# First layer of a graph network: other places for the pick matmuls and for ScalarE's small steps

### What does this kernel compute?

```python
# N = 6250 nodes, D = 128, E = 200000 edges sorted by dst, 8 edge types, 4 node types
# first layer
neigh_sum = segment_sum(x[src], dst); deg = segment_sum(1, dst)
mean = where(deg > 0, neigh_sum / max(deg, 1), x)
x1 = layernorm(x + relu(concat([x, mean]) @ W.T + b))
# second layer
Q, K, V = type_matmul(x1, W_Q | W_K | W_V, node_type)
k_t = type_matmul(K[src], W_edge, edge_type)
attn = sparse_softmax(sum(Q[dst] * k_t) / sqrt(D) * mu[edge_type], dst)
out = layernorm(x1 + segment_sum(V[src] * attn, dst))
```

### Which lines change?

The places of the 18 picks among the 49 slot sums become a list written out instead of every 2.7 places. TensorE's wait for the first group of one-hot matrices of the next tile moves from the last place of an iteration to place 2 of the next one, since the first pick moves from place 0 to place 3. On ScalarE the copy of the high keys moves from behind copy 11 to behind copy 12, the copy of the transposed x from 11 to 13, that of the transposed mean from 13 to 14, and the square root (`deviation`) from behind copy 16 to behind copy 17, the last. Under the old formula the places are 0, 3, 6, 9, 11, 14, 17, 20, 22, 25, 28, 30, 33, 36, 39, 41, 44, 47.

```diff
-            PICK_AT = [-(-c * TILES // GCOLS) for c in range(GCOLS)]
+            PICK_AT = [3, 4, 7, 10, 14, 17, 18, 19, 22, 24, 25, 28, 29, 31, 33, 37, 42, 44]
             RUN_AT = (2, 23)
             HOT_AT = [PICK_AT[q * BATCH] - 1 for q in range(1, BATCHES)]
 ...
-                    if i + 2 < ND and h == TILES - 1:
-                        wait_hot(i + 2, 0)
+                    if 0 < i < ND - 1 and h == 2:
+                        wait_hot(i + 1, 0)
                     slot_sum(i, h)
 ...
-                    if late and c == 11:
+                    if late and c == 12:
                         copy_high(late)
-                    if early and c == 11:
+                    if early and c == 13:
                         copy_x(early)
-                    if early and c == 13:
+                    if early and c == 14:
                         copy_mean(early)
-                    if early and c == 16:
+                    if early and c == GCOLS - 1:
                         deviation(early)
```

### Where does the old version spend its time?

How to read it: one execution, slowest core, us unless ns; L and a number is a source line. 1 busy time by engine, 2 the same in 40 slices (tenths; PEclk the granted TensorE clock), 3 DMA queues, 4 the chain that set the end, 5 groups by cost and what they waited for, 6 DMA issues and landing times.

```text
span 3011.0 us, 38408 instructions
## 1 busy us (share of the span) xinstructions
PE 2385.2 (79%) x13802; PEld 1833.9 (61%) x13802; DVE 1535.5 (51%) x4730; ACT 1164.9 (39%) x2057; POOL 2230.9 (74%) x2302
## 2 busy tenths in 40 slices
PE   2799999999999677777777777777777777777777
PEld 1566777777777455655565556555655566555655
DVE  8788888888888333333333333333333333333334
ACT  5455565666666233223232333232323332322223
POOL 6877777777777377777777777777777777777774
PEclk8899999999999788888888888888888888888888
DMA  7255555555555434434444444444443444344432
GB/s 183 68 151 151 163 165 160 158 158 156 158 166 160 137 115 117 117 113 117 116 117 114 117 117 117 113 116 116 117 117 115 116 116 116 113 117 117 117 114 72
DMA packets 256960, 384.03 MB, mean 128 GB/s; under 512 B 100640, under 2 KB 189003, under 8 KB 250625
## 3 DMA queue, kind: packets, MB, share of 16 engines
q0 software_dynamic: 108112, 273.13, 32.8%
q1 hardware_dynamic: 146833, 107.53, 11.4%
q10 hardware_dynamic: 1824, 0.92, 0.1%
HBM read 304.30 MB, written 77.13 MB: 127 GB/s over the span
## 4 chain that ended last, share of the span: by engine, by line
POOL 51%; issue 18%; PE 18%; DVE 11%; ACT 1%; DMA 0%; POOLq 0%; DVEq 0%; SPq 0%
POOL ring L722 49%; PE banks L777 7%; PE banks L803 3%; PE banks L769 2%; PE banks L850 2%; DVE more_belongs L1414 2%; PE banks L855 1%; DVE sums L1382 1%; PE banks L862 1%; DVE sums L1383 1%; POOL ring L717 1%; DVE run_sums L1425 1%; PE banks L792 1%; ACT picks L1138 1%; DVE ring L1429 0%
## 5 line engine op out<-in xcount | busy, mean ns | idle before, releaser
L722 POOL DMA_INDIRECT ring<-kv_table,src_n x1563 | 1479.6, 947 | 476.2 <-issue 476.2
L1005 PE MATMUL banks<-identf,ring 128*128 128x128 f32 x1568 | 293.2, 349 | 485.4 <-DMA ring<-kv_table,src_n 483.8
L1661 DVE COPY sums<-banks 128x512 f32<-128x512 f32 x392 | 261.0, 689 | 719.1 <-PE banks L1021 717.1
L777 PE MATMUL banks<-sums,picks 128*126 128x385 bf16 x2401 | 579.2, 329 | 28.6 <-ACT picks L1138 20.2
L717 POOL DMA_INDIRECT ring<-x_part_rows,work x462 | 470.0, 1017 | 142.8 <-issue 140.5
L1138 ACT ACTIVATE picks<-banks 128x343 bf16<-128x343 f32 x882 | 437.9, 512 | 324.0 <-PE banks L769 296.2
L1005 PEld LDWEIGHTS banks<-identf,ring 128*128 128x128 f32 x1568 | 241.8, 182 | 508.5 <-DMA ring<-kv_table,src_n 506.7
L1219 ACT ACTIVATE work<-banks,negmax 128x2048 f32<-128x2048 f32 x98 | 192.8, 1968 | 793.7 <-DVE negmax L1607 793.7
L1227 ACT ACTIVATE work<-banks 128x512 f32<-128x512 f32 x392 | 223.3, 596 | 571.5 <-PE banks L1005 558.4
L1604 DVE TENSOR_REDUCE largest<-banks 128x1 f32<-128x2048 f32 x98 | 224.6, 2292 | 359.9 <-PE banks L992 359.9
L777 PEld LDWEIGHTS banks<-sums,picks 128*126 128x126 bf16 x2401 | 315.5, 136 | 143.9 <-ACT picks L1138 37.8
(11 more groups left out here) (260 smaller groups left out, 2251.8 us busy)
## 6 DMA issues: line engine op xcount, KB each, us to landing
kv_table<-ring SPq DMA_DIRECT2D x48, 1024.0 KB
ring<-kv_table,src_n POOLq DMA_INDIRECT x1563, 2.7
sums<-x_typed SPq DMA_DIRECT2D x99, 128.0 KB, 2.8
x_typed<-work SPq DMA_DIRECT2D x49, 256.0 KB, 2.8
ring<-x_part_rows,work POOLq DMA_INDIRECT x462
x_part_rows<-sums SPq DMA_DIRECT2D x7, 675.5 KB, 6.6
src_n<-x_part_rows,work POOLq DMA_INDIRECT x224
sums<-x_rows SPq DMA_DIRECT2D x51, 64.0 KB, 2.8
```

Source lines behind the costliest of these rows:

```text
L722: pool.indirect_dma_start(kv_ring[u][:, j, :], None, table, bass.IndirectOffsetOnAxis(ap=of, axis=0)).then_inc(l1_rows[2 * u + j // RUN], 16)
L777: mm = pe.matmul(bank[2 + i % 2][0:SLOTS, 0:3 * D + 1], picked[:, i % 2, h, 0:SLOTS], x_parts[:, h, 0:3 * D + 1], start=(h == 0), stop=(h ...
L1005: tr = pe.transpose(bank[KEY_BANK[g]][:, j * P:(j + 1) * P], kv_ring[k.u][:, g * 4 + j, 0:D], identf[:, :])
L1661: dve.tensor_copy(prob[:, g * 4:(g + 1) * 4, :].rearrange("p a b -> p (a b)"), bank[PROB_BANK[g]]).then_inc(prob_copied, 1)
```

### How fast was the old version?

| what | value |
|---|---|
| median of 3 runs | 3013.97 us (3013.04 to 3014.75) |
| the profiled execution's own time / its span | 3012.87 us / 3011.0 us |
| busy over the span: PE, DVE, ACT, POOL | 79%, 51%, 39%, 74% |
| busy in 400 to 600 us: PE, DVE, ACT, POOL | 195.44, 172.76, 120.91, 153.57 of 200 us |
| granted TensorE clock in 400 to 600 us | 1.00 |

### Faster or slower?

Change in run time: +0.70%.

The changed kernel takes 3034.07 us (median of 8 runs, 3030.28 to 3036.72) beside 3013.2 us for the kernel before (median of 8 runs, 3010.8 to 3014.91). The ratio is 1.0070, with a 95% interval of 1.0059 to 1.0081: slower by 21 us. Slower had been forecast, but with 3024 us and a range up to 3030 us; the loss is twice the predicted one.

The account below looks back on a forecast made before the run. It took the first layer's TensorE-VectorE loop, 1.06 + 11.82 + 0.12 + 5.36 = 18.36 us, as the bound; growth of 0.20 to 0.30 us over some 45 iterations adds 9 to 13 us, giving 3024 us, range 3004 to 3030 us.

Parts of the forecast that it names:

- The freed wait is worth nothing: Head of each first-layer iteration: TensorE's 0.41 us wait behind ScalarE's last pick copy only becomes a wait for VectorE.
- Two more picks cost 0.30 us, less some slack: Places 16 to 27: six picks instead of four add 0.30 us; up to 0.1 us slack leaves 0.20 to 0.30 us.
- VectorE's chain stays 11.82 us: First-layer loop: VectorE's copy of the low-key product to the end of the typed products, counted as 11.82 us.
- The rival: First layer: TensorE sets the pace, 0.41 us kept in 45 iterations, 18 us, 2996 us; chance of over 0.2% faster 0.2.

### Why was the prediction right in direction and wrong in size?

**The main cause.** The first layer's period is set by a loop that goes through two engines: low-key product on TensorE (the keys times the weights of four edge types, L862), VectorE's copy of it and everything in VectorE's program order up to the typed products (the rows split by node type, L1471), key projection on TensorE (L850), and TensorE's work from there to the next low-key product. The change put six picks where four had been in that last stretch, and that costs 0.28 us in each iteration, 13 of the 21 us over some 45 iterations. VectorE's part of the loop also grew, by 0.2 us, which makes the other 8 to 9 us. With the changed kernel's ScalarE order mended by one place in both, six picks there gave a period of 18.64 us (ratio to the kernel before 1.0036) and four gave 18.36 us (ratio 0.9997). Dense picks alone, put into the otherwise untouched kernel before, made it slower by a ratio of 1.0052 (1.0036 to 1.0069).

**The freed wait is worth nothing: right.** The prediction said that TensorE's wait behind the square root at the head of an iteration would only turn into a wait for VectorE. With ScalarE's square root moved behind its last pick copy and nothing else, 0.29 us of that wait went and the time stayed (ratio 1.0003, period 18.36 us). In the changed kernel the wait is gone altogether and TensorE waits instead on VectorE's sums, three places ahead of the key projection: 0.21 us marked in the period from 594.70 us, at most 0.3 us in the others.

**Two more picks cost 0.30 us, less some slack: nearly right.** The time from the end of the typed products to the low-key product grew from 0.12 + 5.36 = 5.48 us to 0.06 + 5.71 = 5.77 us, by 0.29 us. The prediction subtracted up to 0.1 us of the 0.12 us between typed products and key projection as slack, and that was wrong. With the root alone moved, the key projection starts 0.06 us after the typed products, but its eight matmuls take 1.16 us instead of 1.09 us, and the two cancel: the same 5.48 us.

**VectorE's chain stays 11.82 us: this step failed.** The prediction took the time from VectorE's copy to the end of the typed products as fixed, since its operations are the same. It grew to 12.0 us in most iterations, 0.2 us per period, and that term makes the loss 21 us and not 12 us: (18.84 - 18.35) x 34 periods is 17 us in the steady part, and the rest comes in the first nine and the last iterations. Two things were overlooked. First, the copy of the transposed x comes two pick copies later on ScalarE, so that the transpose of the mean waits for it (L822, 0.3 us), the first product comes 0.13 us later after the low-key product, and VectorE's bias add (L1451) starts 0.08 us later after its copy of the low keys. Second, VectorE's one-hot compares (L1383) usually take 0.30 us, but some take longer. The bias add and two of the compares, in the kernel before and then, at the same places of VectorE's order, in the changed kernel:

```profile
591.01 0.27 DVE L1451 TENSOR_TENSOR ring<-banks,bias_b 128x128 f32<-128x128 f32 x1
...
592.59 0.30 DVE L1383 TENSOR_SCALAR sums<-iota_k,keys_g 128x344 bf16<-128x344 bf16 x1
...
595.03 0.39 DVE L1383 TENSOR_SCALAR sums<-iota_k,keys_g 128x344 bf16<-128x344 bf16 x1
```

```profile
600.75 0.29 DVE L1451 TENSOR_TENSOR ring<-banks,bias_b 128x128 f32<-128x128 f32 x1
...
602.35 0.48 DVE L1383 TENSOR_SCALAR sums<-iota_k,keys_g 128x344 bf16<-128x344 bf16 x1
...
604.96 0.30 DVE L1383 TENSOR_SCALAR sums<-iota_k,keys_g 128x344 bf16<-128x344 bf16 x1
```

In the mean of the 34 periods the compare ahead of the normalised rows takes 0.46 us instead of 0.30 us, and the one at 604.96 takes 0.32 us instead of 0.38 us. With the 0.08 us of the bias add, 0.08 + 0.16 - 0.07 = 0.17 us, this is nearly all of the 0.19 us by which the typed products start later. Over 0.38 us were 15 of 630 compares from 330 to 970 us before (none over 0.40 us) and 125 of 610 after (121 over 0.40 us). Of 128 compares of the changed kernel that began 0.5 to 0.7 us after the start of a GpSimd gather call, 125 were such slow ones, and of the other 482 none; the slow ones ended 0.9 to 1.1 us after that start.

In the changed kernel, the copy of x put back by one place restored 11.81 us and took 0.20 us off the period. But the late copy is neither needed for the longer chain nor enough for it. In the kernel before with only the picks moved, ScalarE's order was untouched and the first product was early, and the chain still took 12.02 us in most periods, with 152 of 612 compares slow. In the changed kernel with only two picks taken out of the stretch, the copy and the first product stayed as late and the bias add started as late, and the chain took 11.84 us in 24 of 34 periods. Nor does the number of slow compares decide: 100 of 615 were slow with the copy of x put back, at 11.81 us. What differs in the traces is where in the chain they fall. That a meeting with gathers sets most of the extra 0.2 us is read from the timing of the slow compares; no run took the gathers away, so it stays open how it divides from the copy's delay.

**Everything together.** With both undone (four picks in the stretch, and the copy of x back by one place) the changed kernel has the time of the kernel before (3012.38 beside 3012.96 us), with its root and first pick as late as the change wants them. The rival, that TensorE sets the pace and 18 us would be won, is excluded by the same run and by the root moved alone (ratio 1.0003).

**Hidden further limits.** With four picks in the stretch but the copy still late, undisturbed periods were 18.38 us, but TensorE waited for gathered rows in others, and the time was 3029.3 us beside 3016.19 us. Gathers that overlap VectorE's long compare of 1.09 us (L1414) are held: 2.06 us instead of 0.95 us at worst. Every one of the 35 gather calls over 1.25 us in the kernel before, and of 51 with four picks, overlapped L1414. The Trainium skill, "SBUF — State Buffer", section "Who interferes with whom", says that a VectorE instruction with two SBUF inputs contends with a GpSimd instruction that reads SBUF. L1414 reads both inputs from SBUF and a gather call reads its row numbers from there, and this trace agrees. The same page, section "SBUF: two separate sides", says that whichever of the two starts first has the shared ports for its whole instruction, and the other blocks. By the starts in the trace it was not so here: a call that started 0.16 us ahead of L1414 (815.35 against 815.51) was the one held.

With four picks taken out of the stretch, so that nine lay ahead of the key projection, the way from key projection to low-key product shrank to 5.04 us, but undisturbed periods stayed at 18.40 us. The key projection came mostly 0.38 to 0.47 us after the typed products, as TensorE waited for ScalarE's pick copies, and the ratio was 1.0044.

### What carries over to other kernels?

When two engines hand work back and forth once per iteration, add up the loop itself (here 1.06 + 11.82 + 0.12 + 5.36 us) before you fill gaps: an engine that is 98% busy with a marked wait need not be the limit, and work may go anywhere except between the loop's own two points. Place filler after TensorE has handed over to VectorE and before VectorE hands back, and no denser than the engine that empties its banks can follow. Treat a chain of many small operations beside software gathers as having a length that depends on phase: with its bias add 0.08 us later it grew by 0.2 us at a period of 18.84 us and by 0.02 us at one of 18.38 us, and a run has to tell which.

### What did the runs show of the hardware beyond that?

A held gather ends at a fixed time after the VectorE operation that holds it. Two pairs, GpSimd and VectorE, from the kernel before:

```profile
588.63 1.58 POOL L717 DMA_INDIRECT ring<-x_part_rows,work  x1 [0.30 <-issue]
```

```profile
588.31 1.09 DVE L1414 TENSOR_TENSOR more_belongs<-work,iota_g 128x896 bf16<-128x896 f32 x1
```

588.63 + 1.58 = 590.21 is 0.81 us after 588.31 + 1.09 = 589.40; in the kernel with four picks 815.35 + 2.06 = 817.41 is 0.81 us after 815.51 + 1.09 = 816.60. From 330 to 970 us every gather call over 1.25 us, 243 calls in the eight kernels together, ends 0.81 to 0.83 us after the end of an L1414. Which of the two starts first does not decide it: 38 of the 243 calls had started 0.14 to 0.16 us ahead of L1414 and were held, while the 194 that started up to 0.10 us ahead of one took at most 0.97 us.

These meetings also seem to lock GpSimd to VectorE; this is read from sums, as no run changed the gathers alone. In the kernel before, GpSimd never waits for TensorE and TensorE never for rows, and still 14 gathers take 14 x (1.008 + 0.304) = 18.36 us, the period: one call per period is held for just as long as GpSimd is ahead. In the changed kernel, with a period of 18.84 us, only 4 calls in 34 periods are held over 1.25 us, the gathers average 0.980 us, need 17.97 us per period, run ahead, and wait for buffers.
